# A weight split on GpSimd in three pieces of 256 columns instead of one of 768

## The chip, the cores and the metric

The kernel runs on the 8 NeuronCores of one Trainium2 chip. The metric is the device time of the slowest core in microseconds (us). The cores don't talk to each other: each pair works on one of four sequences of 256 tokens, and each core of a pair writes one half of the output rows. The compute engines are TensorE (PE), VectorE (DVE), ScalarE (ACT) and GpSimd (POOL); SyncE (SP) issues the transfers.

## The reference

Two layers in a row, each of a half-weighted feed-forward, an attention and the same feed-forward again, all behind a layer norm and with a residual. All matrices have a model width of 256.

```python
x = x + 0.5 * L0_ffn(layernorm(x))     # mixture of experts, called "moe0" in the kernel
x = x + L0_attn(layernorm(x))          # rotary attention, "rope"
x = x + 0.5 * L0_ffn(layernorm(x))     # the same weights again, "moe1"
x = x + 0.5 * L1_ffn(layernorm(x))     # LoRA experts, "lora0"
x = x + L1_attn(layernorm(x))          # masked attention, "mark"
x = x + 0.5 * L1_ffn(layernorm(x))     # "lora1"

def L0_ffn(x):                          # 16 experts of width 176, 4 chosen out of 2 of 4 groups
    weights, indices = gate(x)          # sigmoid scores, top 2 groups, top 4 experts, normalised
    combine = einsum('tk,tke->te', weights, one_hot(indices, 16))
    h1 = einsum('td,eid->tei', x, W1); h3 = einsum('td,eid->tei', x, W3)
    g = silu(h1) * h3 * combine[:, :, None]
    y = einsum('tei,edi->td', g, W2)
    return y + silu(x @ Ws1.T) * (x @ Ws3.T) @ Ws2.T      # plus a shared expert of width 352
```

## The kernel before

The hidden units of the mixture of experts (the shared expert's 352, filled up to 384, and 16 x 176) are cut into 25 chunks of 128, numbered c = 0 to 24. The weights of a chunk are 768 columns on 128 partitions: columns 0 to 255 are its part of W1 (m = 0), 256 to 511 that of W3 (m = 1), and 512 to 767 that of W2. They arrive in float32. A product in float32 accuracy is put together from three bf16 products, so every chunk is split once, in moe0, into a high half `w_hi` (a bf16 copy, ScalarE, line 1240) and a low half `w_lo` (the float32 value minus `w_hi`, GpSimd, line 1230). Chunk 1 alone is split by VectorE (lines 1257 and 1261). moe1 uses the same halves again, so the splitting goes on during moe0 only.

**The order of the work.** It is written out by hand, as one program for each engine, tied by semaphores. SyncE loads the chunks one after another into ten staging buffers; the load of chunk c waits until chunk c - 10 is split. ScalarE does chunks 0 to 3 around the first layer norm, chunk 4 after the gate's sigmoid, chunks 5 and 6 after it has made the high half of g of chunk 0, chunk 7 after that of chunk 1, and so on, chunk n + 6 after `high(n)`. GpSimd follows ScalarE, one instruction for a chunk. TensorE does `first_up` (chunk 0, with the gate's logits in it), then for each chunk `up(c)`, 12 products into h1 and h3 in PSUM, and from c = 4 on `down(c - 4)`, 6 products that add to y. `up(c)` waits until the chunk is split (`is_split`), and from c = 4 on until the buffer of h1 and h3 is free.

**VectorE** makes g of each chunk: `gated(n)` is a multiplication by the combine weights from PSUM (line 319, from chunk 3 on) and one by h3 from PSUM (line 322); `gated_low(n)` is line 329, the low half of g from two inputs in SBUF. Between them, after the sigmoid, it works out the routing (lines 349 to 396), a chain of some 25 instructions, nearly all on 32 columns and nearly all with both inputs in SBUF. It ends in `comb` (line 396). After `up(5)`, TensorE waits for `comb`, transposes it (line 497) and goes on.

The line numbers of the profile for the code that is touched:

Of the kernel before, what the change touches and what calls it, by code (L numbers as in the profile page):

```python
# [25 lines left out]
NB, SEQ, D = 4, 256, 256  # L26
# [9 lines left out]
CW = 3 * D  # L36
STAGES = 10
EARLY = 4
BY_VECTOR = 1
# [81 lines left out]
def build(nc, x_in, gate_in, wall_in, wmisc_in, cf_in, cb_in, out):  # L121
    with ExitStack() as ctx:
        def sb(name, cols, dt=F32):
            return ctx.enter_context(nc.sbuf_tensor(name, [P, cols], dt))
# [4 lines left out]
        def sem(name):  # L129
            return ctx.enter_context(nc.semaphore(name))  # L130
# [8 lines left out]
        w_hi, w_lo = (sb(n, CH * CW, BF16) for n in ("w_hi", "w_lo"))  # L139
        scratch = sb("scratch", STAGES * CW)  # L140
        w_stage = [scratch[:, s * CW:(s + 1) * CW] for s in range(STAGES)]
# [55 lines left out]
        w_hi_done, w_lo_done = sem("w_hi_done"), sem("w_lo_done")  # L197
# [6 lines left out]
        ln_var, ln_root, dve_steps = sem("ln_var"), sem("ln_root"), sem("dve_steps")  # L204
        link = Steps(nc.vector, dve_steps)

        def is_split(eng, c):

            if c == BY_VECTOR:
                eng.wait_ge(vector_split, 1)  # L210
            else:
                eng.wait_ge(w_lo_done, c + 1 - (c > BY_VECTOR))

        def tile(a, q, n=D):
            return a[:, q * n:(q + 1) * n]
# [50 lines left out]
        def ln_tensor(pe, S, psT, n=NT, warm=WARM_LN):  # L266
            keep_warm(warm)

            for k in range(KT):
                for q in range(n):  # L270
                    if k == 0:
                        pe.wait_ge(S["xn"], q + 1)
                    tp = nc.tensor.transpose(tile(psT[k], q, P), xn[:, q * D + k * P:q * D + (k + 1) * P], ident)  # L273
                tp.then_inc(S["tp"], 1)
            if warm:
                keep_warm(WARM_COPY)
# [9 lines left out]
        def xT(q, k, n=NT):  # L286
            return xTf[:, (n * k + q) * P:(n * k + q + 1) * P]
# [147 lines left out]
        def moe_tensor(pe, S):  # L435

            ln_tensor(pe, S, moe_psT, warm=WARM_LN if S.place else 0)

            def logits():
                pe.wait_ge(S["xtf"], KT)  # L440
                pe.wait_ge(ld_gate, 16)
                for q in range(NT):
                    for k in range(KT):
                        mm = nc.tensor.matmul(tile(psG, q, E), xT(q, k), tile(gate, k, E), start=(k == 0), stop=(k == KT - 1))  # L444
                mm.then_inc(S["logits"], 1)

            def product(c, m, k, w, xs, first=False, last=False):
                at = slice(c * CW + m * D + k * P, c * CW + m * D + (k + 1) * P)
                return nc.tensor.matmul((h1(c), h3(c))[m], w[:, at], xs[:, k * SEQ:(k + 1) * SEQ], start=first, stop=last,  # L449
                                        skip_group_check=(c == 0))  # L450

            def first_up():

                for k in range(KT):
                    pe.wait_ge(S["xhi"], k + 1)
                    for w, done in ((w_hi, w_hi_done), (w_lo, w_lo_done)):
                        pe.wait_ge(done, 1)
                        for m in range(2):
                            product(0, m, k, w, xT_hi, first=(m == k == 0 and w is w_hi))
                logits()  # L460
                for k in range(KT):
                    pe.wait_ge(S["xlo"], k + 1)
                    for m in range(2):
                        mm = product(0, m, k, w_hi, xT_lo, last=(k == KT - 1))
                mm.then_inc(S["up"], 1)

            def up(c):
                is_split(pe, c)
                if c >= SLOTS:
                    pe.wait_ge(S["h_free"], c - SLOTS + 1)  # L470
                for m in range(2):
                    for k in range(KT):
                        for w, xs in ((w_hi, xT_hi), (w_hi, xT_lo), (w_lo, xT_hi)):
                            mm = product(c, m, k, w, xs, first=(k == 0 and w is w_hi and xs is xT_hi),
                                         last=(k == KT - 1 and w is w_lo))
                mm.then_inc(S["up"], 1)

            def down(c):
                pe.wait_ge(S["glo"], c + 1)
                at, s = slice(c * CW + 2 * D, (c + 1) * CW), c % G_SLOTS  # L480
                for q in range(NT):
                    for n, (g, w) in enumerate(((ghi_s, w_hi), (ghi_s, w_lo), (glo_s, w_hi))):
                        mm = nc.tensor.matmul(psY[q], tile(g[s], q, P), w[:, at], start=(c == 0 and n == 0),  # L483
                                              stop=(c == CH - 1 and n == 2))
                    if c == CH - 1:
                        mm.then_inc(S["y"], 1)
                if c < CH - 1:
                    mm.then_inc(S["down"], 1)

            first_up()  # L490
            for c in range(CH):
                if c:
                    up(c)
                if c == SLOTS + 1:
                    pe.wait_ge(S["comb"], 1)
                    for q in range(NT):
                        mm = nc.tensor.transpose(tile(psC, q, P), tile(comb, q, P), ident)
                    mm.then_inc(S["combT"], 1)
                if c >= LAG:
                    down(c - LAG)  # L500
            for c in range(CH - LAG, CH):
                down(c)
# [407 lines left out]
        def rope_pool(pool, S):  # L910
            nc.gpsimd.memset(V.rearrange("p (n c) -> p n c", c=VW)[:, :, HD:HD + 1], 1.0).then_inc(S["v_one"], 1)

            pool.wait_ge(S["k_hi"], NT)
            val, hi, lo = rope_key(1)
            nc.gpsimd.tensor_tensor(lo, val, hi, ALU.subtract).then_inc(S["k_lo"], 1)
# [290 lines left out]
        @block.sync  # L1206
        def _(sp):
            for q in range(NT):
                sp.dma_start(tile(x, q), x_in[q * P:(q + 1) * P, :]).then_inc(ld_x[q], 16)
            sp.dma_start(cf[:, 0:FIRST], cf_in[:, 0:FIRST]).then_inc(ld_ident, 16)  # L1210
            for c in range(CH):
                if c >= STAGES:

                    is_split(sp, c - STAGES)
                sp.dma_start(w_stage[c % STAGES], wall_in[c]).then_inc(ld_w[c % STAGES], 16)
                if c == 0:
                    sp.dma_start(gate[:, :], gate_in).then_inc(ld_gate, 16)
            sp.dma_start(cf[:, FIRST:], cf_in[:, FIRST:]).then_inc(ld_cf, 16)
            sp.dma_start(cb[:, :], cb_in).then_inc(ld_cb, 16)
            sp.dma_start(wm[:, :], wmisc_in).then_inc(ld_wm, 16)  # L1220
            sp.wait_ge(lora[1]["x_new"], 1)
            sp.dma_start(out, x_own).then_inc(st_out, 16)
            sp.wait_ge(st_out, 16)

        @block.gpsimd
        def _(pool):
            for n, c in enumerate(c for c in range(CH) if c != BY_VECTOR):
                at = slice(c * CW, (c + 1) * CW)
                pool.wait_ge(w_hi_done, n + 1)
                nc.gpsimd.tensor_tensor(w_lo[:, at], w_stage[c % STAGES], w_hi[:, at], ALU.subtract).then_inc(w_lo_done, 1)  # L1230
            rope_pool(pool, rope)
            mark_pool(pool, mark)

# [130 lines left out]
```

## Time and profile before

| | before |
|---|---|
| device time, three runs | 214.04, 215.40 and 216.72 us, median 215.4 |
| span of the profiled execution, slowest core (6) | 212.8 us; the other cores 209.2 to 212.6 |
| the profiled execution's own time | not listed apart from its span; the median of the runs is 2.6 us above the span |
| TensorE busy | 190.5 us, 90% of the span |
| VectorE, ScalarE busy | 149.3 us (70%), 115.0 us (54%) |
| GpSimd busy | 49.1 us (23%), of it 40.6 us in 24 instructions of line 1230 |
| moe0, from the first product of `first_up` to the last of `down(24)` | 10.15 to 70.3 us |

The busy shares are means over the whole span. GpSimd is busy nearly all the time up to 60 us and hardly at all after that, so what it does can matter in moe0 only. The mean granted clock of TensorE was between 0.952 and 0.968 of full speed on the eight cores.

### The profile page before, as it was taken

To read this page: it belongs to the slowest core of one execution; us is meant where nothing else is said; L and a number is where in the kernel's file an instruction comes from. 1 tells how busy PE (TensorE), PEld (TensorE's weight loads), DVE (VectorE), ACT (ScalarE), POOL (GpSimd) and SP (SyncE) were. 2 spreads that over 40 slices of the span, in tenths; PEclk is the share of its full clock that TensorE was granted. 3 is DMA by queue.
4 is the path that set the end of the run, shared out by engine and by line. 5 is a ranking of instruction groups with operands and counts; after the bars stand their busy time and mean duration, and the time that the engine had idled before them with its cause. 6 is when DMAs were issued, how large, how long until landed. Compare 5 with 4: busy or idle time off the path is not lost.

```text
span 212.8 us, 4195 instructions; the slowest of 8 cores (209.2 to 212.8 us)
## 1 busy us (share of the span) xinstructions
PE 190.5 (90%) x1605; PEld 144.4 (68%) x1612; DVE 149.3 (70%) x403; ACT 115.0 (54%) x254; POOL 49.1 (23%) x39
## 2 busy tenths in 40 slices
PE   7299489999999998898899999999999989798764
PEld 2178368888888454577647988888887657356542
DVE  2579989987665657999465886565566569878562
ACT  2575267876733517899355354233335334769540
POOL 0375759998830003200000000000000001520000
PEclk9757969999999999999799999999999999999988
DMA  5999937899200000000000000000000000000000
GB/s 98 297 289 334 291 98 211 216 202 328 118 0 3 0 2 0 0 3 3 0 0 5 0 3 0 0 5 0 3 0 0 3 0 0 2 3 0 5 0 25
DMA packets 4772, 13.55 MB, mean 64 GB/s; under 512 B 656, under 2 KB 1296, under 8 KB 4624
## 3 DMA queue, kind: packets, MB, share of 16 engines
q1 hardware_dynamic: 4752, 13.27, 21.3%
q8 instruction: 13, 0.21, 0.4%
q14 instruction: 7, 0.06, 0.1%
HBM read 13.14 MB, written 0.13 MB: 62 GB/s over the span
## 4 chain that ended last, share of the span: by engine, by line
PE 64%; DVE 22%; ACT 6%; DMA 3%; issue 3%; SPq 1%; ACTq 0%; DVEq 0%
PE pp L449 28%; PE pp L483 15%; PE pp L264 6%; DMA scratch<-in_wall 3%; DVE scratch L607 3%; DVE nmax L601 3%; PE pp L1183 2%; PE pp L762 2%; ACT scratch L650 2%; ACT scratch L641 2%; PE pp L880 2%; DVE run L381 1%; PE pp L273 1%; PE pp L707 1%; PE pp L444 1%
## 5 line engine op out<-in xcount | busy, mean ns | idle before, releaser
L449 PE MATMUL pp<-xT_hi,w_hi 128*128 128x256 bf16 x200 | 55.8, 283 | 3.0 <-ACT xT_hi L410 2.7
L449 PE MATMUL pp<-xT_hi,w_lo 128*128 128x256 bf16 x200 | 55.7, 282 | 0.0
L449 PE MATMUL pp<-xT_lo,w_hi 128*128 128x256 bf16 x200 | 55.3, 282 | 0.0
L1230 POOL TENSOR_TENSOR w_lo<-scratch,w_hi 128x768 bf16<-128x768 f32 x24 | 40.6, 1696 | 19.2 <-ACT w_hi L1240 18.4
L419 ACT ACTIVATE silu<-pp 128x256 f32<-128x256 f32 x50 | 18.8, 378 | 31.5 <-PE pp L449 31.5
L319 DVE TENSOR_TENSOR scaled<-silu,pp 128x256 f32<-128x256 f32 x44 | 18.4, 418 | 21.4 <-ACT silu L419 21.4
L329 DVE TENSOR_TENSOR glo<-g,ghi 128x256 bf16<-128x256 f32 x50 | 28.7, 573 | 3.9 <-ACT ghi L425 3.1
L425 ACT ACTIVATE ghi<-g 128x256 bf16<-128x256 f32 x50 | 20.6, 412 | 17.1 <-DVE g L322 16.8
L483 PE MATMUL pp<-w_hi,ghi 128*128 128x256 bf16 x100 | 27.5, 275 | 0.0
L483 PE MATMUL pp<-w_hi,glo 128*128 128x256 bf16 x100 | 27.4, 274 | 0.0
L483 PE MATMUL pp<-w_lo,ghi 128*128 128x256 bf16 x100 | 27.4, 274 | 0.0
L449 PEld LDWEIGHTS pp<-xT_hi,w_hi 128*128 128x128 bf16 x200 | 19.7, 100 | 7.3 <-ACT xT_hi L410 4.2
L264 PE MATMUL pp<-w_hi 128*128 128x512 bf16 x89 | 22.0, 379 | 0.5 <-issue 0.2
L449 PEld LDWEIGHTS pp<-xT_hi,w_lo 128*128 128x128 bf16 x200 | 20.3, 101 | 3.0
L449 PEld LDWEIGHTS pp<-xT_lo,w_hi 128*128 128x128 bf16 x200 | 20.3, 102 | 2.8
L1106 POOL MEMSET V<- 128x16 bf16 x1 | 0.2, 168 | 91.6 <-DVE xTf L281 91.6
L1240 ACT ACTIVATE w_hi<-scratch 128x768 bf16<-128x768 f32 x24 | 19.8, 831 | 2.6 <-DMA scratch<-in_wall 2.5
L641 ACT ACTIVATE scratch<-pp,nmax 128x256 f32<-128x256 f32 (+1 forms) x48 | 17.5, 493 | 2.9 <-DVE nmax L601 2.9
L322 DVE TENSOR_TENSOR g<-scaled,pp 128x256 f32<-128x256 f32 x44 | 18.1, 412 | 0.1
L264 PEld LDWEIGHTS pp<-w_hi 128*128 128x128 bf16 x96 | 9.2, 98 | 8.8
L601 DVE TENSOR_REDUCE nmax<-pp 128x4 f32<-128x1024 f32 (+1 forms) x12 | 12.4, 1040 | 2.9 <-PE pp L707 2.9
L720 PE MATMUL pp<-cf,scratch 128*128 128x128 f32 x80 | 12.0, 278 | 1.6 <-DVE scratch L607 1.5
(182 smaller groups left out, 309.0 us busy)
## 6 DMA issues: line engine op xcount, KB each, us to landing
scratch<-in_wall SPq DMA_DIRECT2D x25, 384.0 KB, 7.7
wm<-in_wmisc SPq DMA_DIRECT2D x1, 2312.0 KB, 12.6
cf<-in_const_f SPq DMA_DIRECT2D x1, 353.0 KB, 6.6
x<-in_x SPq DMA_DIRECT2D x2, 128.0 KB, 2.6
cb<-in_const_bf SPq DMA_DIRECT2D x1, 224.0 KB, 6.6
out<-x_own SPq DMA_DIRECT2D x1, 128.0 KB, 1.7
cf<-in_const_f SPq DMA_DIRECT2D x1, 72.5 KB, 3.4
gate<-in_gate SPq DMA_DIRECT2D x1, 16.0 KB, 5.3
```

What stands on the lines that cost most here:

```text
L264: nc.tensor.matmul(ps, src[:, 0:P], src[:, P:P + 512], start=True, stop=True)
L319: nc.vector.tensor_tensor(a, silu_s[s], psC, ALU.mult).then_inc(S["scaled"], 1)
L322: nc.vector.tensor_tensor(g_s[s], a, h3(n), ALU.mult).then_inc(S["h_free"], 1)
L329: nc.vector.tensor_tensor(glo_s[s], g_s[n % SLOTS], ghi_s[s], ALU.subtract).then_inc(S["glo"], 1)
L419: nc.scalar.activation(silu_s[n % SLOTS], h1(n), ACT.Silu).then_inc(S["silu"], 1)
L425: nc.scalar.activation(ghi_s[n % G_SLOTS], g_s[n % SLOTS], ACT.Copy).then_inc(S["ghi"], 1)
L449: return nc.tensor.matmul((h1(c), h3(c))[m], w[:, at], xs[:, k * SEQ:(k + 1) * SEQ], start=first, stop=last, skip_group_check=(c == 0))
L483: mm = nc.tensor.matmul(psY[q], tile(g[s], q, P), w[:, at], start=(c == 0 and n == 0), stop=(c == CH - 1 and n == 2))
L601: nc.vector.tensor_reduce(m, src.rearrange("p a (c k) -> p a c k", c=2), axis=AX, op=ALU.max, negate=True).then_inc(S["nmax"], 1)
L641: e = nc.scalar.activation(Pr[q][:, (2 * a + c) * nk:(2 * a + c + 1) * nk], psS[q][:, a * 512 + c * nk:a * 512 + (c + 1) * nk], ACT.Exp, b ...
L1230: nc.gpsimd.tensor_tensor(w_lo[:, at], w_stage[c % STAGES], w_hi[:, at], ALU.subtract).then_inc(w_lo_done, 1)
L1240: nc.scalar.activation(w_hi[:, c * CW:(c + 1) * CW], w_stage[c % STAGES], ACT.Copy).then_inc(w_hi_done, 1)
```

## The change

GpSimd subtracts a chunk in three instructions of 256 columns, each with an increment of `w_lo_done`, so this semaphore counts 3 for a chunk. `is_split` takes a part: `up(c)` now waits for two parts of chunk c, `down(c)` for all three by a wait of its own that it did not have, SyncE's staging for all three. In `first_up`, the products with `w_lo` wait for one part (m = 0) and for two (m = 1). Nothing else is moved; the arithmetic and the products are the same.

```diff
-        def is_split(eng, c):
+        def is_split(eng, c, part=3):
 
             if c == BY_VECTOR:
                 eng.wait_ge(vector_split, 1)
             else:
-                eng.wait_ge(w_lo_done, c + 1 - (c > BY_VECTOR))
+                eng.wait_ge(w_lo_done, 3 * (c - (c > BY_VECTOR)) + part)
...
                     for w, done in ((w_hi, w_hi_done), (w_lo, w_lo_done)):
-                        pe.wait_ge(done, 1)
                         for m in range(2):
+                            pe.wait_ge(done, 1 if w is w_hi else m + 1)
                             product(0, m, k, w, xT_hi, first=(m == k == 0 and w is w_hi))
...
             def up(c):
-                is_split(pe, c)
+                is_split(pe, c, 2)
...
             def down(c):
+                is_split(pe, c)
                 pe.wait_ge(S["glo"], c + 1)
...
             for n, c in enumerate(c for c in range(CH) if c != BY_VECTOR):
-                at = slice(c * CW, (c + 1) * CW)
                 pool.wait_ge(w_hi_done, n + 1)
-                nc.gpsimd.tensor_tensor(w_lo[:, at], w_stage[c % STAGES], w_hi[:, at], ALU.subtract).then_inc(w_lo_done, 1)
+                for m in range(3):
+                    at = slice(c * CW + m * D, c * CW + (m + 1) * D)
+                    nc.gpsimd.tensor_tensor(w_lo[:, at], tile(w_stage[c % STAGES], m), w_hi[:, at],
+                                            ALU.subtract).then_inc(w_lo_done, 1)
```

GpSimd's program before, from its start to the first work of the attention (AK and V belong to that):

```order
L1225 UNCONDITIONAL_BRANCH [waits barrier_Pool_Activation_PE_DVE_SP_gather]
L1230 ISA
L1230 TENSOR_TENSOR w_lo<-scratch,w_hi 128x768 [waits w_hi_done] x24
L911 MEMSET V 128x32
L915 TENSOR_TENSOR AK<-scratch,AK 128x16x32 [waits rope_k_hi]
```

And with the change, its first three chunks (21 more follow in the same way):

```order
L1226 UNCONDITIONAL_BRANCH [waits barrier_Pool_Activation_PE_DVE_SP_gather]
L1232 ISA
L1232 TENSOR_TENSOR w_lo<-scratch,w_hi 128x256 [waits w_hi_done]
L1232 TENSOR_TENSOR w_lo<-scratch,w_hi 128x256 x2
L1232 TENSOR_TENSOR w_lo<-scratch,w_hi 128x256 [waits w_hi_done]
L1232 TENSOR_TENSOR w_lo<-scratch,w_hi 128x256 x2
L1232 TENSOR_TENSOR w_lo<-scratch,w_hi 128x256 [waits w_hi_done]
L1232 TENSOR_TENSOR w_lo<-scratch,w_hi 128x256 x2
```

24 instructions became 72, and of a chunk's three only the first waits for ScalarE.

TensorE's program where the first `down` begins, before (pp3 holds y, pp0 h1 and h3):

```order
L449 MATMUL pp0<-xT_lo,w_hi 128x256
L449 MATMUL pp0<-xT_hi,w_lo 128x256
L483 MATMUL pp3<-w_hi,ghi0 128x256 [waits moe0_glo]
L483 MATMUL pp3<-w_lo,ghi0 128x256
L483 MATMUL pp3<-w_hi,glo0 128x256
```

And with the change:

```order
L449 MATMUL pp0<-xT_lo,w_hi 128x256
L449 MATMUL pp0<-xT_hi,w_lo 128x256
L484 MATMUL pp3<-w_hi,ghi0 128x256 [waits moe0_glo,w_lo_done]
L484 MATMUL pp3<-w_lo,ghi0 128x256
L484 MATMUL pp3<-w_hi,glo0 128x256
```

No product has moved; the first of each `down` waits for a second semaphore.

## Rows read from the trace of the kernel before

**Rows 1.** Timeline of GpSimd, core 6: start, length (us), instruction, count.

```profile
8.48 1.63 POOL L1230 TENSOR_TENSOR w_lo<-scratch,w_hi 128x768 bf16<-128x768 f32 x1 [8.05 <-ACT w_hi L1240]
12.15 3.87 POOL L1230 TENSOR_TENSOR w_lo<-scratch,w_hi 128x768 bf16<-128x768 f32 x2 [2.04 <-ACT w_hi L1240]
16.41 1.64 POOL L1230 TENSOR_TENSOR w_lo<-scratch,w_hi 128x768 bf16<-128x768 f32 x1 [0.40 <-ACT w_hi L1240]
20.26 3.25 POOL L1230 TENSOR_TENSOR w_lo<-scratch,w_hi 128x768 bf16<-128x768 f32 x2 [2.21 <-ACT w_hi L1240]
23.67 1.64 POOL L1230 TENSOR_TENSOR w_lo<-scratch,w_hi 128x768 bf16<-128x768 f32 x1 [0.17 <-ACT w_hi L1240]
29.01 19.54 POOL L1230 TENSOR_TENSOR w_lo<-scratch,w_hi 128x768 bf16<-128x768 f32 x11 [3.70 <-ACT w_hi L1240]
```

**Rows 2.** The chain that ended last, core 6: start, us, what.

```profile
28.59 2.56 PE pp L449 x12
...
32.20 1.31 PE pp L449 x12
33.51 0.66 PE pp L483 x6
```

**Rows 3.** Timeline of TensorE, cores 6 and 2, where it waits for the routing.

```profile
27.47 0.44 PE L497 MATMUL pp<-cf,comb 128*128 128x128 f32 x2 [3.44 <-DVE comb L396]
...
26.52 0.44 PE L497 MATMUL pp<-cf,comb 128*128 128x128 f32 x2 [2.92 <-DVE comb L396]
```

**Rows 4.** Timeline of VectorE in moe0, core 6.

```profile
9.29 1.24 DVE L1257 CAST w_hi<-scratch 128x768 bf16<-128x768 f32 x1 [2.19 <-DMA scratch<-in_wall]
...
14.43 1.63 DVE L354 TENSOR_TENSOR run<-rsmall 128x32 f32<-128x32 f32 x1
...
16.43 1.67 DVE L357 TENSOR_TENSOR run<-run 128x32 f32<-128x32 f32 x1
...
18.58 0.42 DVE L322 TENSOR_TENSOR g<-silu,pp 128x256 f32<-128x256 f32 x1
...
20.09 1.86 DVE L381 TENSOR_TENSOR run<-run 128x32 f32<-128x32 f32 x2
...
22.33 1.45 DVE L381 TENSOR_TENSOR run<-run 128x32 f32<-128x32 f32 x2
23.81 1.52 DVE L384 TENSOR_SCALAR rsmall<-rsmall 128x2 f32<-128x2 f32 x1
...
26.99 0.42 DVE L396 TENSOR_TENSOR comb<-rsmall 128x256 f32<-128x256 f32 x1
```

**Rows 5.** The same instructions of VectorE in moe1, core 6.

```profile
115.10 0.19 DVE L354 TENSOR_TENSOR run<-rsmall 128x32 f32<-128x32 f32 x1
...
121.22 0.42 DVE L396 TENSOR_TENSOR comb<-rsmall 128x256 f32<-128x256 f32 x1
```

**Rows 6.** Timelines of core 2: VectorE, then GpSimd.

```profile
15.83 0.19 DVE L357 TENSOR_TENSOR run<-run 128x32 f32<-128x32 f32 x1
16.06 0.19 DVE L358 TENSOR_REDUCE rsmall<-run 128x8 f32<-128x32 f32 x1
16.28 1.32 DVE L362 SCALAR_TENSOR_TENSOR rsmall<-rsmall,score 128x32 f32<-128x32 f32 x1
...
15.92 1.64 POOL L1230 TENSOR_TENSOR w_lo<-scratch,w_hi 128x768 bf16<-128x768 f32 x1 [0.50 <-ACT w_hi L1240]
```

**Rows 7.** Groups of GpSimd's instructions by line and form: count, busy us, mean ns.

```profile
L1110 POOL TENSOR_TENSOR AK<-kvf,AK 128x256 bf16<-128x256 f32 x2 | 1.4, 676 | 3.3 <-ACT AK L1027 3.3
L915 POOL TENSOR_TENSOR AK<-scratch,AK 128x512 bf16<-128x512 f32 x1 | 1.2, 1156 | 22.9 <-ACT AK L853 22.9
...
L1120 POOL TENSOR_TENSOR x_own<-x_own,own_a 128x256 f32<-128x256 f32 x1 | 0.7, 726 | 0.1
```

**Rows 8.** Timeline of VectorE, core 6: low half of g beside GpSimd, and after it.

```profile
40.69 0.98 DVE L329 TENSOR_TENSOR glo<-g,ghi 128x256 bf16<-128x256 f32 x1 [0.15 <-ACT ghi L425]
...
61.81 0.42 DVE L329 TENSOR_TENSOR glo<-g,ghi 128x256 bf16<-128x256 f32 x1
```

**Rows 9.** Windows of TensorE, core 6, then core 2: busy, granted clock, DMA share, GB/s.

```profile
28.50:29.00 0.50, 0.50 (x4) 0.50 0.24 96
...
28.00:29.00 1.00, 1.00 (x12) 1.00 0.25 90
```

## The prediction

> **What bounds the kernel now.** I read the timeline of GpSimd first, because the change is there, then the chain of waits, then the two engines at either side of the subtraction. TensorE never waits for a `w_lo`: its waits in moe0 end on the routing or on ScalarE's and VectorE's operands. From 32 us on it runs without a gap, 1.31 us for an `up` and 0.66 us for a `down` [rows 2], 1.97 us for a chunk, while GpSimd made 11 chunks in 19.54 us [rows 1], 1.78 us each. So an earlier signal for the first 512 columns, taken alone, is worth nothing. The largest stall in moe0 is the one before the transpose of `comb`, 3.44 us on core 6 [rows 3], and its cause is VectorE's routing chain.
>
> That chain is where GpSimd matters. From line 354 to the start of `comb` it takes 14.43 to 26.99, 12.56 us, in moe0 [rows 4], and 115.10 to 121.22, 6.12 us, in moe1 [rows 5], with the same instructions and an idle GpSimd. The 6.4 us between them sit in five places: line 354 takes 1.63 us instead of 0.19, line 357 1.67, the two pairs of line 381 1.86 and 1.45 (a few tenths undisturbed), line 384 1.52. Laid over GpSimd's timeline, each begins just after a subtraction has begun and ends as that ends: 14.43 to 16.06 against the second of the pair that ends at 16.02, 16.43 to 18.10 against 16.41 to 18.05, 23.81 to 25.33 against 23.67 to 25.31 [rows 1, 4]. A VectorE instruction that meets a running subtraction is thus held until the whole of it is over. Not all kinds are: on core 2 a reduction ran from 16.06 to 16.25 within the subtraction that began at 15.92, and the next instruction, with two inputs in SBUF, was held to 17.60 [rows 6]. At a boundary between two subtractions that follow each other the waiting instruction gets in: the first pair of line 381 ended at 21.95, when the fifth and sixth subtraction (20.26 to 23.51) met at 21.89 [rows 1, 4]. This is the mechanism of the whole case: a held instruction waits for one piece, and a piece gets shorter.
>
> **The price of a piece.** No 256-column subtraction of this form is in the trace. A chunk of 768 costs 1.63 us back to back, 3.25 us for two [rows 1]; 512 columns took 1.156, 256 columns 0.676 and, in float32, 0.726 us [rows 7]. The first two give 1.9 ns a column and some 0.17 us that each instruction pays. I take 0.65 us from start to start (0.676 less the 0.02 to 0.03 by which neighbours overlap), 1.95 us a chunk, because that row also writes bf16. The ends are 0.54 (a third of 1.63, no fixed price) and 0.72 us. The Trainium skill, page "GPSIMD Engine Reference", section "Performance versus the Vector engine", puts a two-input element at about 2.6 cycles of 1.2 GHz; by that 256 columns are 0.55 us, the cut is free, and the sum below ends nearer to 3 us; the rows with their slope and fixed part decide for 0.65.
>
> **The change part by part.**
>
> The cast of line 1257 is held by chunk 0: it begins at 9.29 and ends 0.42 us after 10.11, where that subtraction ends [rows 1, 4]. In pieces the boundary after it is at 8.48 + 2 x 0.65 = 9.78, so it ends at 10.20, 0.33 us earlier, and with it the copy of x, the logits and the sigmoid. The third piece of chunk 0 is late by as much; `first_up` needs only the first two.
>
> The routing. Line 354 comes at 14.10. One held instruction gets in at each boundary, so within GpSimd's work a step takes one piece. VectorE's own split of chunk 1 still holds chunk 2, which ends near 14.4, as before; chunks 3 and 4 run without a gap to 16.35 and 18.3. Lines 354 to 357 get out at 14.44, 15.09, 15.74 and 16.39 (before: 18.10); the reduction passes, the next is held to 17.05, and g of chunk 0 starts at 17.1 instead of 18.58 [rows 4]. ScalarE takes 1.68 us from there to GpSimd's chunk 5 (18.58 to 20.26), now 18.8. The low half of g and the two-input instructions before it come to the free time around 18.3 to 19.0. Chunks 5, 6 and 7 then run as one row from 18.9 to about 24.8, since they are released earlier than they end, and the held ones get out one for a piece: line 381 at 19.6, 20.2, 20.9 and 21.5, line 384 at 22.2, the two of line 386 at 22.8 and 23.5, the low half of chunk 1 at 24.4, line 390 at 24.9. `comb` starts 0.68 us later, as in the undisturbed tail: 25.6 instead of 26.99. **Gain 1.4 us.** It isn't more since the held time is spread over more instructions (some 14 waits of up to 0.65 us instead of five of up to 1.5), and GpSimd's work in the window grew by 0.3 us a chunk. With pieces of 0.72 the same walk gains 0.6, with 0.54 it gains 2.8 us.
>
> The clock. Behind its stall core 6 ran at the granted clock 0.50, the 1.2 GHz level, and core 2 at 1.00 [rows 9]; core 2's stall was 2.92 us [rows 3]. The first `up` behind it took 2.56 us instead of 1.31, and with the part of the next `down` the low clock cost 1.6 us [rows 2]. The new stall is some 2.7 us (TensorE is ready 0.6 us earlier too), shorter than on the core that kept its clock. So it may save 1.6 us more, on each core apart; the slowest decides, so I count a third of it, 0.5 us.
>
> The steady part. A piece row costs GpSimd 1.95 us a chunk plus the 0.15 us that each low half of g takes out of it (1.78 against 1.63, rows 1): 2.10 us, above TensorE's 1.97. Chunk 8 begins 2.02 us behind the start of `comb` (26.99 to 29.01), at 27.6; its second piece is there at 29.0, and `up(8)`, with the clock high, wants it at 30.9. The lead of 1.9 us shrinks by 0.13 a chunk over 16 chunks, 2.1 us. It just lasts, or costs 0.2 us at the very end; if the clock falls the lead is 3.5 us. `down(c)` is four chunks later and finds all three parts done. VectorE's low half of g, 0.98 us beside GpSimd and 0.42 alone [rows 8], waits at most 0.65 us now, and gets shorter.
>
> At nothing: the second semaphore of `down` (every `up` from chunk 4 on has two and starts in step), the same waits in moe1, which are satisfied; 48 more increments; SyncE's staging, whose chunks 15 to 24 are released between 1 us earlier and 1 us later, more than 5 us ahead of ScalarE's use; the transfers behind them are needed after 70 us.
>
> Sum: -1.4 - 0.5 = -1.9 us on a span of 212.8, 210.9. The runs' median lies 2.6 us above the span, so 213.5 us, with 212.6 to 214.0 for this case as the clock stays or falls.
>
> **The rivals.**
>
> *No change* (chance 0.17). If what counts is how long GpSimd works in the window and not where it is cut, the held time stays 6.4 us, or the two instructions that TensorE needs are held as long: 215.2 us. For it speaks that the window has five chunks of work in either case; against it, that GpSimd stands idle from 18.05 to 20.26 now, for a g that was itself held, and that this gap closes.
>
> *GpSimd becomes the bound: slower* (0.13). Its place is `up(24)`, whose two parts are there at 27.6 + 16.7 times the chunk's time; before, `up(24)` began at 65.4. It decides from 2.26 us a chunk on, which is a piece of 0.70 with 0.15 for g. At 0.72 the `comb` gain is 0.6, chunk 8 begins at 28.4, and the parts are there at 28.4 + 16.7 x 2.31 = 67.0: +1.6 us, 217.0. The row of 0.726 us speaks for it, the row of 0.676 against it.
>
> *More than one gets in* (0.15). Core 2's line 357, which began at 15.83, ran to 16.02 beside a subtraction begun at 15.92 [rows 6]: for about 0.1 us after its start a piece holds nobody. With three starts a chunk, two short instructions may pass at many of them. Then `comb` is ready 2.5 to 4 us earlier, the stall is nearly gone with the low clock behind it, and GpSimd's lead limits the rest: 3 to 5 us, 211.4.
>
> **How the numbers follow.** The forecast has 0.55. The range of 211.0 to 216.7 takes in the unknown price of a piece and the runs' own scatter of 1.3 us to either side of their median; outside are the better half of the last rival and the worse half of the slower one. 2%, about what a measurement of this kernel can tell from no change, is 4.3 us: faster by that needs 211.1, which only the last rival reaches, 0.09; slower by that needs pieces of some 0.8 us, 0.02; within 0.89.
>
> **What would show it.** Right: line 1232 at 0.65 to 0.70 us in 72 instructions; no VectorE instruction of 32 columns above 0.85 us in the routing; line 354 to `comb` in 11.5 us instead of 12.56; chunks 5 to 7 as one row; the stall at line 498 under 3 us; GpSimd without a gap from 28 us to beyond 60. Wrong: routing instructions that are held over two pieces, a wait of line 449 on line 1232, or a piece above 0.70 us.

## The result, and the profile after

| | before | after |
|---|---|---|
| device time, median | 215.4 us (214.04 to 216.72) | 213.19 us (212.19 to 214.04, 6 runs) |
| ratio, 95% interval | | 0.9895 [0.9853, 0.9936] |
| span of the slowest core | 212.8 us (core 6) | 210.9 us (core 1) |
| start of comb's transpose, mean of the 8 cores | 27.00 us | 25.68 us |
| start of moe0's last product, mean of the 8 cores | 69.05 us | 67.31 us |
| cores whose clock falls behind that transpose | 6 of 8 | 2 of 8 |

The kernel is 1.05% faster, 2.2 us. Nearly all of it is in moe0, before 70 us: its last product starts 1.74 us earlier. Some executions fall into a slower state, in which one die's granted clock is lower (230.01 us in one run of hold_6 below), and all medians and ratios here are of the other runs. GpSimd on core 1, the slowest of the profiled execution (timeline: start, length, instruction, count, idle time before it):

```profile
8.19 2.24 POOL L1232 TENSOR_TENSOR w_lo<-scratch,w_hi 128x256 bf16<-128x256 f32 x3 [7.76 <-ACT w_hi L1243]
11.52 6.33 POOL L1232 TENSOR_TENSOR w_lo<-scratch,w_hi 128x256 bf16<-128x256 f32 x9 [1.09 <-ACT w_hi L1243]
18.35 5.94 POOL L1232 TENSOR_TENSOR w_lo<-scratch,w_hi 128x256 bf16<-128x256 f32 x9 [0.51 <-ACT w_hi L1243]
27.03 35.72 POOL L1232 TENSOR_TENSOR w_lo<-scratch,w_hi 128x256 bf16<-128x256 f32 x51 [2.75 <-ACT w_hi L1243]
```

Against [rows 1]: chunks 2 to 4 and chunks 5 to 7 have each become one row, since their release comes earlier than their end; the 2.21 us of idle time before chunk 5 are 0.51 now. Chunks 8 to 24 are a single row as well, 51 pieces in 35.72 us, 0.70 us a piece and 2.10 us a chunk.

VectorE in the same time (timeline, core 1), to be read beside [rows 4]:

```profile
13.81 0.32 DVE L354 TENSOR_TENSOR run<-rsmall 128x32 f32<-128x32 f32 x1
14.05 0.70 DVE L355 TENSOR_TENSOR run<-rsmall 128x32 f32<-128x32 f32 x1
14.79 0.59 DVE L356 TENSOR_TENSOR run<-run,cf 128x32 f32<-128x32 f32 x1
15.41 0.59 DVE L357 TENSOR_TENSOR run<-run 128x32 f32<-128x32 f32 x1
16.04 0.19 DVE L358 TENSOR_REDUCE rsmall<-run 128x8 f32<-128x32 f32 x1
16.26 0.37 DVE L362 SCALAR_TENSOR_TENSOR rsmall<-rsmall,score 128x32 f32<-128x32 f32 x1
16.67 0.42 DVE L322 TENSOR_TENSOR g<-silu,pp 128x256 f32<-128x256 f32 x1
...
18.57 1.19 DVE L381 TENSOR_TENSOR run<-run 128x32 f32<-128x32 f32 x2
...
21.06 0.57 DVE L384 TENSOR_SCALAR rsmall<-rsmall 128x2 f32<-128x2 f32 x1
...
25.02 0.42 DVE L396 TENSOR_TENSOR comb<-rsmall 128x256 f32<-128x256 f32 x1
```

Line 357, 1.67 us before, takes 0.59; lines 355 and 356, not held before, take 0.70 and 0.59. The steps from 14.79 to 15.41 and on are the distance of two pieces' ends. No single instruction of 32 columns takes over 0.70 us. From line 354 to comb it is 11.21 us instead of 12.56. That number is 11.21 or 11.22 on six of the cores, 11.08 and 11.45 on the other two, and 11.08 to 11.28 in a second profiled execution (after_again below), so it is a property of the program and not of one execution. It divides in three (starts of the instructions, typical cores):

| us | before | change |
|---|---|---|
| line 354 to g of chunk 0 (first line 322) | 4.15 | 2.86 |
| to g of chunk 1 (second line 322) | 3.41 | 3.13 |
| to comb (line 396) | 5.00 | 5.22 |
| sum | 12.56 | 11.21 |
| rows that take over 0.12 us longer than the same rows in moe1, and by how much together | 5 rows, 6.8 us | 12 rows, 5.4 us |

The whole gain is made on the way to the first g. The last third got longer, because GpSimd now works all through it.

TensorE before the transpose, on core 1 (timeline), against [rows 3]:

```profile
25.50 0.44 PE L498 MATMUL pp<-cf,comb 128*128 128x128 f32 x2 [2.99 <-DVE comb L396]
```

The granted clock behind it, on core 1 and then on core 4 (windows: busy, clock, DMA share, GB/s). Core 1 went down to 0.50, the 1.2 GHz level, as core 6 did in [rows 9]; core 4 kept 1.00:

```profile
27.00:28.00 1.00, 1.00 (x7) 0.50 0.47 170
...
27.00:28.00 1.00, 1.00 (x12) 1.00 0.30 117
```

### The profile page after: what moved, and what is told of

The parts are those of the page before. It is cut to its first block, busy times and chain, and to the rows that moved or that the text cites. A ratio compares the mean times of both kernels' runs of the same rounds, so it can differ in the third digit from the quotient of the medians.

```text
span 210.9 us, 4300 instructions; the slowest of 8 cores (209.1 to 210.9 us)
## 1 busy us (share of the span) xinstructions
PE 191.0 (91%) x1612; PEld 144.3 (68%) x1612; DVE 144.5 (69%) x403; ACT 114.9 (54%) x254; POOL 58.7 (28%) x87
## 4 chain that ended last, share of the span: by engine, by line
PE 66%; DVE 20%; ACT 7%; issue 3%; DMA 2%; SPq 1%; DVEq 0%; ACTq 0%
PE pp L449 29%; PE pp L484 16%; PE pp L264 6%; DVE scratch L608 3%; DVE nmax L602 3%; DMA scratch<-in_wall 2%; PE pp L1184 2%; ACT scratch L651 2%; PE pp L763 2%; ACT scratch L642 2%; PE pp L881 2%; PE pp L273 1%; PE pp L708 1%; PE pp L444 1%; DVE run L381 1%
## 5 line engine op out<-in xcount | busy, mean ns | idle before, releaser
L1232 POOL TENSOR_TENSOR w_lo<-scratch,w_hi 128x256 bf16<-128x256 f32 x72 | 50.2, 733 | 12.1 <-ACT w_hi L1243 12.1
L329 DVE TENSOR_TENSOR glo<-g,ghi 128x256 bf16<-128x256 f32 x50 | 26.1, 523 | 2.9 <-ACT ghi L425 2.2
L264 PE MATMUL pp<-w_hi 128*128 128x512 bf16 x96 | 23.5, 379 | 0.0
```

What stands on the lines that cost most here:

```text
L264: nc.tensor.matmul(ps, src[:, 0:P], src[:, P:P + 512], start=True, stop=True)
L329: nc.vector.tensor_tensor(glo_s[s], g_s[n % SLOTS], ghi_s[s], ALU.subtract).then_inc(S["glo"], 1)
L1232: nc.gpsimd.tensor_tensor(w_lo[:, at], tile(w_stage[c % STAGES], m), w_hi[:, at], ALU.subtract).then_inc(w_lo_done, 1)
```

## Experiments

All ratios are against the kernel before, with its runs on the same chip. "Routing" is the time from the start of line 354 to that of comb. All kernels below keep the old single wait for a whole chunk unless the text says otherwise; `cuts(c)` gives the widths of the pieces of chunk c. In the rows below VectorE's and TensorE's lines are 6 higher than in the kernel before (line 354 is 360).

### The pieces without the earlier signals: one_signal

Against the change:

```diff
-                is_split(pe, c, 2)
+                is_split(pe, c)
```

(also in `first_up`, which waits for all three parts of chunk 0)

> Three pieces of 256 as in the change, but every waiter waits for all three parts of a chunk, as before. Theory A (the hold by the length of a piece is all of the gain; the earlier signal is worth nothing except at the end of GpSimd's lead): comb is transposed at 25.7 us on the mean of the cores, as with the change (25.68; 27.00 before), line 354 to comb 11.2 us; up(24) is now held by the third piece on cores with the high clock, up to 0.6 us. About 213.5 us. Rival B (the gain comes from TensorE's earlier start on the first 512 columns): comb and time go back to those of before, 215.4.

Ratio 0.9893 [0.9871, 0.9915], 213.06 us. Routing 11.08 to 11.22 us; the transpose starts at 25.75 us on the mean of the cores (change: 25.68). The kernel's time keeps the whole gain without one earlier signal. What the change's words speak of, a signal for each piece, is not what pays; rival B falls. The trace shows all the same what the signals do. On the five cores that kept the high clock, the last nine or ten `up` start some 0.09 us late each, and from the transpose to the last product it is 41.76 to 41.88 us, against 41.22 to 41.42 with the change (five late `up`): the expected loss is there, 0.5 us. On the three cores whose clock fell it is 42.5 us in both kernels. The slowest core of the profiled execution, core 1, is one of these, so the kernel's time doesn't show the loss. At the start, where `first_up` now waits for the whole of chunk 0, line 354 comes at least 6.68 us after ScalarE's first high half, against 6.54 us on four cores of the change.

### One part of the cut at a time: cut_0, cut_2_7, cut_8_24

```diff
+        def cuts(c):
+            return [D] * 3 if c == 0 else [CW]      # cut_0
+            return [D] * 3 if 2 <= c <= 7 else [CW] # cut_2_7
+            return [D] * 3 if c >= 8 else [CW]      # cut_8_24
```

> Only chunk 0 is cut in three, all others are whole. Theory A: line 1257's cast is held to a piece's end, comb comes 0.3 to 0.4 us earlier than before on the mean of the cores, the routing from line 354 on takes 12.5 us as before. Within noise of before, 215.0. Rival B: nothing moves.

> Only chunks 2 to 7 are cut in three, those that GpSimd works on during the routing; chunk 0 and chunks 8 to 24 are whole. Theory A: line 354 to comb takes 11.2 us as with the change, comb comes 1.0 us earlier than before, and GpSimd has its old 1.78 us a chunk afterwards, so TensorE has a lead of over 3 us at up(24). 213.4 us. Rival B: comb as before, 215.4.

> Only chunks 8 to 24 are cut in three. Theory A: comb as before (27.0 on the mean of the cores), GpSimd 2.10 us a chunk from there, no wait of TensorE on it as up(24) begins later than with the change; 215.4 us. Rival C (the shorter holds of the low half of g in the steady part also save time): line 329 falls from 0.98 to 0.65 us and the time falls by over 0.5 us.

| | ratio, 95% interval | routing | transpose starts, mean | cores with the fall of the clock |
|---|---|---|---|---|
| before | | 12.55 (12.10 on core 2) | 27.00 | 6 |
| cut_0 | 0.9947 [0.9908, 0.9986] | 12.11 on six cores, 12.55 on two | 26.56 | 3 |
| cut_2_7 | 0.9950 [0.9934, 0.9967] | 11.22 | 25.84 | 5 |
| cut_8_24 | 1.0003 [0.9966, 1.0039] | 12.55 | 26.98 | 5 |
| the change | 0.9895 [0.9853, 0.9936] | 11.21 | 25.68 | 2 |

cut_2_7 has the change's routing to 0.01 us: the held time comes from the subtractions that run beside it and from no others. The time fell only half as far as the change's, though, by 0.5% where 0.9% had been expected: the clock fell on five cores in its profiled execution, and the routing starts at 14.15 us on the mean against 13.97. On its three cores with the high clock it is 40.83 us from the transpose to the last product, as before, so the lead lasts there. cut_8_24 brings nothing in the kernel's time, and the five cores whose clock fell gain nothing behind the transpose, so the shorter holds of the low half of g in the steady part, where TensorE never waits for it, are worth nothing (rival C falls). One thing expected of it did not hold: on the three cores with the high clock the last `up` do start late, and the same stretch takes 41.8 us instead of 40.8. Cutting chunks 8 to 24 is thus a cost of 1 us on such a core with the old single wait and of 0.5 us with the change's earlier signal. The kernel that this points to, chunks 0 and 2 to 7 in three pieces and the rest whole, was not run; six_early below is its like with smaller pieces. cut_0 gained more than I had expected. The earlier cast was one part; the other is that on six cores line 357 was through before chunk 4's subtraction began (on core 1 it ended at 16.20, the subtraction began at 16.37), so only the instruction after the reduction met it, and the routing was 0.44 us shorter; core 2 of the kernel before had come out like that too [rows 6]. The clock fell on three cores there, with stalls of 2.6 to 3.1 us on the other five.

### What the reads cost in all: write_only

```diff
+                    if 2 <= c <= 7:
+                        nc.gpsimd.memset(w_lo[:, c * CW + o:c * CW + o + width], 0.0).then_inc(w_lo_done, 1)
+                    else:
```

> Every chunk is one instruction, but for chunks 2 to 7 GpSimd writes zeros into w_lo (a memset of 768 columns) instead of subtracting; the low halves of these chunks are missing from the result. It takes GpSimd's reads out of the routing. Theory A (VectorE is held by a GpSimd instruction that reads SBUF): line 354 to comb falls from 12.55 us to that of moe1, 6.1 us, TensorE hardly stalls before the transpose, no fall of its clock behind it; 210 to 211 us, the most that any cut of the routing's subtractions can give. Rival D (the routing of moe0 is slow for another reason as well, as the loads that run beside it): it stays above 8 us.

Ratio 0.9700 [0.9661, 0.9739], 208.64 us, below the 210 to 211 us expected. The routing takes 7.6 us (7.2 and 7.3 on two cores), more than the 6.1 expected. GpSimd, then VectorE, on core 0 (timelines):

```profile
18.26 1.47 POOL L1238 MEMSET w_lo<- 128x768 bf16 x2 [1.74 <-ACT w_hi L1254]
20.59 0.74 POOL L1238 MEMSET w_lo<- 128x768 bf16 x1 [0.86 <-ACT w_hi L1254]
```

```profile
16.10 0.42 DVE L328 TENSOR_TENSOR g<-silu,pp 128x256 f32<-128x256 f32 x1 [1.08 <-ACT silu L425]
...
18.80 0.41 DVE L387 TENSOR_TENSOR run<-run 128x32 f32<-128x32 f32 x2
19.24 0.51 DVE L390 TENSOR_SCALAR rsmall<-rsmall 128x2 f32<-128x2 f32 x1
...
20.77 0.19 DVE L397 TENSOR_TENSOR rsmall<-rsmall,score 128x32 f32<-128x32 f32 x1
```

The pair of line 387 (before: 381) ran at full speed while GpSimd made two writes one after the other, and line 397 (before: 391) within a single one, so a GpSimd instruction that only writes does not hold a VectorE instruction with two inputs in SBUF. One instruction was held all the same, line 390 (before: 384), a tensor_scalar, 0.51 us instead of 0.17, to the end of the second write. What is left above moe1's 6.1 us is mainly no hold at all: g of chunk 0 waits 1.08 us for ScalarE's silu (0.35 in moe1), and the low half of g 0.44 us for its high half. Rival D, which wanted more than 8 us, falls. A write takes GpSimd 0.74 us and a subtraction 1.63, so this kernel takes out more than half of GpSimd's time in the routing together with the reads, and the total alone doesn't tell the two apart; that two-input instructions run at full speed within a write does. Reads and length together cost 5 us of routing and 6.4 us of the kernel's time, and the change took a third of the latter.

### The length of a piece: two_halves, six_early, six_all

```diff
+            return [384] * 2                        # two_halves
+            return [P] * 6 if c <= 7 else [CW]      # six_early
+            return [P] * 6                          # six_all
```

> All chunks in two pieces of 384 columns, one look for the curve over the length of a piece: 12.55 us (768 columns), 11.2 (256) and 9.5 (128) from line 354 to comb are known. Theory A (a held instruction waits for a piece, and one gets in at each boundary): 11.7 to 12.1 us; GpSimd 1.9 us a chunk in the steady part. Rival E (the total work of GpSimd counts): 12.5 us or more.

> Chunks 0 and 2 to 7 in six pieces of 128 columns, chunks 8 to 24 whole. Theory A: a held instruction waits for at most a piece of some 0.40 us instead of 0.65, line 354 to comb takes 9.5 to 10.5 us against 11.2, comb comes near 24.5; 212.5 us. Rival E (VectorE loses what GpSimd works, however it is cut): GpSimd's longer work in the window (2.4 us a chunk) makes it 12 us or more; 214 us or more.

> All chunks in six pieces of 128 columns, no early signal. Theory A: comb as with six_early, but GpSimd needs 2.4 to 2.6 us a chunk and becomes the bound: TensorE waits for line 1230's pieces from about chunk 12 on, up(24) starts near 68 us against 65 us before; 217 to 219 us, slower than before. Rival (pieces cost a third of what I take, the fixed part overlaps): 212.5 us.

| columns of a piece in the routing | 768 | 384 | 256 | 128 |
|---|---|---|---|---|
| routing, us | 12.55 | 11.2 (12.06 on one core) | 11.2 | 9.4 to 9.8 |
| of it to g of chunk 0 | 4.15 | 3.0 | 2.9 | 2.3 |
| to g of chunk 1 | 3.4 | 2.7 | 3.1 | 3.2 |
| to comb | 5.0 | 5.5 | 5.2 | 4.1 |
| held time | 6.8 in 5 rows | 5.4 in 7 | 5.4 in 12 | 3.7 in 16 |

six_early: 0.9775 [0.9727, 0.9822], 210.12 us where 212.5 was expected, and the clock fell behind the transpose on no core. two_halves, one run: 214.66 us, which shows its routing but not how its time compares. six_all: 1.0194 [1.0152, 1.0237], 219.25 us, slower than before.

The curve is not the one that either theory gave. In the routing halves are as good as thirds, which I had put 0.5 to 0.9 us apart. A shorter piece shortens each hold but makes more of them, 5 to 7 to 12 rows, and between 384 and 256 columns the two cancel. At 128 columns the hold of a row halves (3.7 us in 16 against 5.4 in 12) while the number of rows grows by a third, to nearly all of the chain's rows with two inputs in SBUF and line 390, and the shorter hold wins. Rival E, that VectorE loses what GpSimd works, falls with six_early: GpSimd works longer in that window than with thirds.

six_all has the early comb and shows the price. Waits of TensorE on core 7, between 5 and 80 us (us in total, times, longest), and GpSimd's groups:

```profile
PE pp L455 <- POOL w_lo L1237: 6.3, 17, 0.5
```

```profile
L1237 POOL TENSOR_TENSOR w_lo<-scratch,w_hi 128x128 bf16<-128x128 f32 x144 | 60.6, 457 | 8.8 <-ACT w_hi L1250 8.8
```

TensorE waited 17 times for GpSimd, 6.3 us in all. From 19.82 us on GpSimd made 119 pieces in 49.95 us, 0.42 us each, so 2.5 us for a chunk against TensorE's 1.97. This is the slower rival of the prediction with its place and mechanism, at a piece for which it is true.

### Keeping GpSimd away while the routing ends: hold_6, hold_6_cut

```diff
+            return [D] * 3 if c <= 5 else [CW]      # hold_6; hold_6_cut: c <= 7
...
                 pool.wait_ge(w_hi_done, n + 1)
+                if c == SLOTS + 2:
+                    pool.wait_ge(moe[0]["comb"], 1)
```

In hold_6_cut `up(c)` waits for two of the three parts besides, and `down(c)` for all, as in the change.

> Chunks 0 and 2 to 5 in three pieces of 256, and GpSimd waits for comb before it subtracts chunk 6, which TensorE needs only after the transpose of comb; from chunk 6 on whole. Theory A: nobody holds the routing's second half, line 354 to comb takes about 8.7 us, comb comes near 23 us, up(6) waits some 0.5 us for its chunk, the clock stays high; 210 us, faster than the change by 3 us. Rival: the late start costs GpSimd its lead and TensorE waits for chunks 6 to 8 as long as it waited for comb; 213 to 215 us.

> GpSimd waits for comb before chunk 6, as in hold_6; now chunks 6 and 7 are cut in three as well, up(c) waits for two parts of three, down(c) for all. Theory A: line 354 to comb 8.5 us as with hold_6; the first low half of g behind comb is held by a piece, not by a whole chunk (1.26 us in hold_6, now about 0.7), and up(6) waits 0.4 us less for its first 512 columns. 209.6 us, 2.7% faster than before and 1.6% faster than the change. Rival: what TensorE waits for there is something else, and it is 210.1 us as hold_6.

hold_6: 0.9754 [0.9692, 0.9816], 209.33 us (three runs, 209.10 to 210.93). GpSimd (up to 50 us) and VectorE on core 4 (timelines):

```profile
18.41 1.94 POOL L1239 TENSOR_TENSOR w_lo<-scratch,w_hi 128x256 bf16<-128x256 f32 x3 [0.56 <-ACT w_hi L1252]
23.07 28.48 POOL L1239 TENSOR_TENSOR w_lo<-scratch,w_hi 128x768 bf16<-128x768 f32 x16 [2.71 <-DVE comb L402]
```

```profile
20.67 0.17 DVE L390 TENSOR_SCALAR rsmall<-rsmall 128x2 f32<-128x2 f32 x1
20.87 0.38 DVE L392 SCALAR_TENSOR_TENSOR rsmall<-run,rsmall 128x16 f32<-128x16 f32 x2
21.29 0.42 DVE L335 TENSOR_TENSOR glo<-g,ghi 128x256 bf16<-128x256 f32 x1
...
22.50 0.43 DVE L402 TENSOR_TENSOR comb<-rsmall 128x256 f32<-128x256 f32 x1
```

With chunks 6 and 7 out of the way the last third of the routing takes 2.7 us instead of 5.2, the whole 8.54 us (8.7 expected). TensorE's wait moves to the weights and is small:

```profile
24.77 0.28 PE L455 MATMUL pp<-xT_hi,w_hi 128*128 128x256 bf16 x1 [0.70 <-POOL w_lo L1239]
```

moe0's last product starts at 64.65 us on the mean of the cores, 4.4 us earlier than before, and the clock fell behind the transpose on no core. hold_6 is 2.5% faster than the kernel before and beats the change (its interval ends at 0.9816, the change's begins at 0.9853). The three cut chunks ahead of it are part of that 2.5%; holding GpSimd with all chunks whole was not run. hold_6_cut is no better: 0.9753 [0.9707, 0.9799], 210.29 us, the last product at 65.17. It ran beside the change on one chip, where the change took 212.59 us. The wait for the weights fell from 0.9 to 0.6 us on core 4, as part of the expected 0.4, but VectorE's first low half of g behind comb still took 0.91 us (0.7 expected), and the transpose's own stall was 0.4 us there. The theory's last 0.5 us was not to be had; its rival's 210.1 us is the nearer.

### The change again: after_again

> The change itself, beside the others on one chip. Theory A: 213.2 us as in its own result, line 354 to comb 11.2 us on every core; the mean start of the routing follows the arrival of chunk 0's load.

0.9867 [0.9815, 0.9918], 212.59 us. Routing 11.08 to 11.28 us.

## Why the prediction was right, and where it missed

213.5 us was forecast and 213.19 measured; the direction, the size and the place of the gain came out. That the span is the forecast 210.9 us to the digit is partly luck. On the slowest core, 6 before and 1 after, the clock fell in both, so the clock's term of 0.5 us was nothing there; what stood in for it is that line 354 starts 0.62 us earlier on core 1 (14.43 to 13.81), not 0.33. The 2.6 us from span to median also held a chance part: in every run whose spans are on record, the kernels' times are 1.7 to 2.2 us above the slowest core's span, so the profiled execution before was simply some 0.8 us faster than the median. Step by step:

- **An earlier signal is worth nothing.** Held for the kernel's time: one_signal. Not for each core: without it 0.5 us is lost at the end of the lead on cores with the high clock, and at the start the cast's term below needs it in part (6.54 us with it, 6.68 without).
- **A held instruction waits for one piece, and one gets in at each boundary.** Held as a mechanism: write_only, the steps of 0.62 us in the rows after. The Trainium skill, page "SBUF — State Buffer", section "Who interferes with whom", says that a VectorE instruction with two SBUF inputs contends with a GpSimd instruction that reads SBUF but not with one that only writes, and that a tensor_scalar can be in a mode that contends with GpSimd. write_only agrees with both: lines 387 and 397 at full speed, line 390 held for 0.34 us; that the mode is the reason for line 390 is not shown. What happens where two GpSimd instructions meet is shown by the rows here: the waiting VectorE instruction gets in.
- **The routing, -1.07 us** (1.4 less the cast's 0.33). Measured -1.35, from 12.56 to 11.21. The walk took 0.65 us for a piece; the steps show 0.62, and nothing bears out the 0.55 us beside it. The five rows of the kernel before hold 6.8 us, not the 6.4 by which the routing of moe0 is longer: in moe1 g waits 0.35 us for ScalarE, a wait that the holds of moe0 hide. The way to g of chunk 0 took 2.86 us (3.0 in the walk), and the forecast that nothing is won behind it was right in sum: -0.28 and +0.22.
- **The cast, -0.33 us.** This term was too large and half hidden. From ScalarE's first high half to line 354 it was 6.87 to 6.98 us before. It is 6.54 on cores 0, 1, 5 and 7, as worked out, and less on cores 4 and 6 (6.05 and 6.50). On core 2 chunk 1's load came later than the piece's end (the cast begins at 9.60), on core 3 it came at 9.27, just behind a boundary, and the third piece held it: 7.28 and 7.16. The mean is 0.25 us shorter. The loads of chunk 0 also landed 0.2 us later in this execution, by the start of ScalarE's first high half (7.33 against 7.13 us on the mean), so the mean start of line 354 went from 14.03 only to 13.97 us. The term was read from core 6 alone, where the load had waited for nothing.
- **The clock, a third of 1.6 us.** The stall was 1.9 to 3.3 us (2.46 on the mean; 2.7 forecast). The clock fell on 2 cores instead of 6. A fall costs 1.7 us before: from the transpose to the last product it was 42.50 us on core 6 with it and 40.83 on core 2 without. With the change it costs 1.3 us (42.58 on core 1, 41.30 on core 4), since at the high clock GpSimd's lead runs out. The slowest core of the profiled execution still had one. The length of the stall alone does not tell: core 1 fell after 2.99 us, but core 3 of the kernel before kept its clock after 3.42. What sets them apart was not settled.
- **The steady part, 2.10 us a chunk, and a lead that just lasts or costs 0.2 us.** 2.10 measured. On core 4, with the high clock, the last five `up` start about 0.09 us late each, and from the transpose to the last product it is 41.30 us against the 40.83 on core 2 before: the lead ran out and cost 0.47 us, more than twice the forecast. up(24) there waited for the second piece from the end:

```profile
62.09 0.27 PE L484 MATMUL pp<-w_hi,glo 128*128 128x256 bf16 x1
62.29 0.28 PE L449 MATMUL pp<-xT_hi,w_hi 128*128 128x256 bf16 x1
```

```profile
61.57 1.29 POOL L1232 TENSOR_TENSOR w_lo<-scratch,w_hi 128x256 bf16<-128x256 f32 x2
```

The products of one stretch are 0.11 us apart, and 62.09 to 62.29 is 0.20; the first of the two last pieces ends between 62.2 and 62.3. This is the wait of line 449 on line 1232 that the prediction lists as a sign of being wrong, at a small size. Two signs of being right were not met either: the stall was 3.29 us on core 2, and line 1232's rows are 0.73 us long on the mean of core 1's 72, with what VectorE holds them up (0.63 us from start to start undisturbed, 0.70 in the steady part).

- **The rivals.** "No change" fell: the idle gap before chunk 5 closed from 2.21 to 0.51 us. "More than one gets in" was not seen in the change: its two-input instructions follow each other at the distance of a piece. "GpSimd becomes the bound" needed a dearer piece, and six_all has it.

The mean of moe0's end over the cores, -1.74 us, is made up of 1.32 us at the transpose and 0.8 us for four more cores that kept their clock (4 of 8 times 1.7), less some 0.4 us at the end of the lead.

## What to carry to other kernels

When a chain of small VectorE instructions is slow in one place and fast in another, lay its long rows over GpSimd's timeline: a held instruction shows as a long duration, not as idle time, and no list of waits names the holder. Then ask first whether GpSimd's work can be put off until the chain is through (one wait, 2.5% here together with the cut of the chunks before it) and only then how finely to cut it; the cut pays while GpSimd keeps its lead over its consumer, and costs a fixed part for each piece. A change's own description can name the wrong benefit: here the signals brought nothing in the kernel's time and the cuts all of it. And look beyond the kernel's time: what is lost on cores that aren't the slowest stands in their traces only.

## What the runs showed of the hardware

- GpSimd's subtraction from start to start without disturbance: 1.63 us for 768 columns, 0.63 for 256 (13.41, 14.04, 14.67 us on core 1). The fixed part of an instruction is therefore about 0.13 us ((3 x 0.63 - 1.63) / 2), less than the 0.17 taken from the rows of the attention.
- Cutting the holds in three did not cut the held time in three: 6.8 us became 5.4. With six pieces it was 3.7.
- Whether a routing instruction starts a tenth of a microsecond ahead of a subtraction or behind it decides over 0.44 us of the chain (12.11 against 12.55 us, cores of one kernel): the price of a hold depends on the phase of two engines that nothing ties together.
- A memset of GpSimd held a tensor_scalar of 2 columns for 0.34 us and left two-input instructions alone.
